# Attention scores of four heads in four row strips of TensorE, from q and k in two float32r parts, with one exponential a step

## The chip, the cores and the metric

The kernel runs on one NeuronCore of a Trainium2 chip. The metric is the device time of one execution in microseconds (us); lower is better. One profiled execution of the kernel before is at hand with its trace, and three timed runs.

## What is computed

A transformer block on x of 4 batches x 1024 tokens x 128 channels, in float32: layer norm, then the sum of x, a hyperbolic attention with 16 heads of 8 channels, and a mixture of 8 experts of which each token uses 2. Cut to what matters for the change:

```python
q = proj_h(v @ Wq.T)      # clip to +-5, channel 0 = sqrt(1 + sum of squares + EPS)
k = proj_h(v @ Wk.T)
vv = (v @ Wv.T)           # 16 heads x 8
sc = (-q0*k0 + sum_c q_c*k_c) / 8**0.5          # 1024 x 1024 for each batch and head
at = softmax(sc)
out = at @ vv
x = x + project(exp_map(mu, out @ Wo.T)) + moe(xn)   # top 2 of 8 experts, gate/up 352 wide
```

## The kernel before

**Tiling.** The 16 heads of a batch are four groups of four (HG = 4); 4 batches give 16 groups, two to an iteration, so there are 8 iterations of 32 steps. A step takes one group, 512 queries and 128 keys. TensorE makes the scores of the four heads (`scores`, L1219 to L1230), each 128 keys x 512 queries in a PSUM bank of its own, banks 0 to 3 (line L1228). ScalarE turns them into exponentials in SBUF, two activations of 1024 columns, for the heads 0, 1 and 2, 3 (L520 to L523). TensorE weighs v with the exponentials of the step before (`weigh`, L1205 to L1214, line L1211): four float32 matmuls of 9 columns each (8 channels and a row sum), one in each of four column strips of the array, into bank 4.

**What goes beside it.** Five stages follow each other: iteration 0 (with router logits, ranks and slots), iteration 1 (q, k, v of two half batches), iterations 2 to 5 (one half batch of q, k, v each and eight expert tiles), iteration 6 (seven expert tiles), iteration 7 (attention only). A list for each stage says at which step each job stands: `gate_up` (L1262 to L1278, line L1276: six float32r matmuls of 256 columns), "x" (2 transposes), "y" (12 matmuls, L1243), "o" (4 transposes of the sums), "vT", "qkv", "part", "aT", "proj". They share bank 7 (LENT) one after another. GU, the gate and up part, stands at 24 of 32 steps, "y" at 8.

**Order on the engines.** TensorE's order in a step is scores(st), weigh(st - 1), gate_up(st), the lent jobs of st. Scores of heads 0 and 1 of step st wait for the first exponential of step st - 1, those of heads 2 and 3 for the second (L1226), because the banks are the same. ScalarE's order is tanh of gate_up(st - 1), the two exponentials of st, then now and then a square, a root or a copy of the q, k split (L512 to L528).

**Precision of the scores.** q and k are split by VectorE and ScalarE into three bfloat16 parts (`split`, parts "first", "rest", "second", "last"), transposed by TensorE (`part_transposes`, 8 bfloat16 transposes a part, L1178) and stored to DRAM (`store_part`, L316 to L320). `load_stack` (L322 to L335) brings a group back as a stack: 72 rows (3 x 3 parts x 8 channels) of k repeated in one order and q in the other, plus zero rows up to 128, so one matmul over 128 rows gives all nine part products of one head. A stack is five DMAs on SP's queue, two of them sources repeated three times. Stack 1 of an iteration is loaded from step 1 on, stack 0 of the next iteration from step `late` on (26 in iterations 2 to 5), after the last part is stored.

**The end.** After the last "y" of iteration 6 (step 27) is stored, POOL gathers the experts' rows with 64 indirect DMAs (L451 to L455), two for each 128 tokens, while iteration 7 runs. VectorE adds them (`add_expert`, L956), the last batch after the last gather and after the last attention sums.

Of the kernel before, what the change touches and what calls it, by code (L numbers as in the profile page):

```python
# [42 lines left out]
HG = 4  # L43
NG = B * H // HG
GB = H // HG
NPART = 3
SROWS = NPART * NPART * DH
KROWS = P
# [40 lines left out]
class Stage:  # L89
# [33 lines left out]
    def use(self, kind, n=0):  # L123
# [5 lines left out]
    Stage(1, 2, qkv=((1, (2, 3, 4, 5, 6), (12, 14, 15)), (2, (11, 13, 15, 16, 18), (24, 25, 26))), late=27),  # L129
    Stage(2, 6, qkv=((2, (2, 4, 6, 10, 13), (19, 21, 24)),), wo=((-2, 28, 30),), ffn=FK, late=26),  # L130
# [4 lines left out]
SPLIT_ACT = {1: "squares", 3: "roots", 5: "first", 7: "second"}  # L135
SPLIT_DVE = {2: ("sums",), 4: ("time",), 6: ("rest",), 8: ("last",)}

SPLIT_ALONE = {1: ("squares", "sums"), 2: ("roots",), 4: ("time", "first"), 5: ("rest",), 6: ("second",), 7: ("last",)}
# [3 lines left out]
             + [("part", hb, t) for hb in range(HEAD_HB) for t in range(NPART)])  # L142
# [13 lines left out]
def block_program(nc, x, wqkv, wo, wr, wpack, out):  # L156
# [4 lines left out]
    qk_d = nc.dram_tensor("qk_parts", (2, B, GB, NPART, DH * HG, S), BF16, kind="Internal").ap()  # L161
# [6 lines left out]
    with ExitStack() as ctx:  # L168
        def sb(name, shape, dt=F32):
            return ctx.enter_context(nc.sbuf_tensor(name, shape, dt))  # L170
# [23 lines left out]
        identb = sb("identb", [P, P], BF16)  # L194
# [34 lines left out]
        partT_1 = ex[:].rearrange("p a h q -> p (a h q)").bitcast(BF16)[:, 0:NPART * 2 * HJ * P].rearrange(  # L229
# [16 lines left out]
        def bank(n, dt=F32):  # L246
# [5 lines left out]
        names = """consts x_loaded w_loaded zeros_set zero_filled vbuf_ones stacks_zero  # L252
# [5 lines left out]
            p0_ready rest_ready p1_ready p2_ready part_stored v_stored  # L258
# [9 lines left out]
        NSTACK = 1 + NPART + 1  # L268
# [31 lines left out]
        def _(sp):  # L300
# [15 lines left out]
            def store_part(b, half, t, src=partT):  # L316

                dst = qk_d.rearrange("w b g t n (a s) -> w b t a g n s", a=2)
                for w in range(2):
                    sp.dma_start(dst[w, b, t, half], src[:, t, w, :]).then_inc(s["part_stored"], 16)  # L320

            def load_stack(g, par):  # L322

                k_rows = qk_d.rearrange("w b g t n s -> w (b g) (t n) s").rearrange("w g (tc h) s -> w g tc (h s)", h=HG)
                q_rows = qk_d.rearrange("w b g t (c h) s -> w (b g) t c (h s)", h=HG)
# [26 lines left out]
            sp.wait_ge(s["stacks_zero"], 4)  # L352
# [51 lines left out]
        def _(pool):  # L404
# [3 lines left out]
            g.memset(identb[:], 0.0).then_inc(c, 1)  # L408
# [3 lines left out]
            pool.wait_ge(c, 5)  # L412
            eye = dict(compare_op=ALU.not_equal, fill=1.0, base=0, pattern=[[-1, P]], channel_multiplier=1)
            g.affine_select(out=ident[:], in_=ident[:], **eye).then_inc(c, 1)
            g.affine_select(out=identb[:], in_=identb[:], **eye).then_inc(c, 1)
# [11 lines left out]
            for i, stack in enumerate((kst[0], qst[0], kst[1], qst[1])):  # L427
                g.memset(stack[64:KROWS], 0.0).then_inc(s["stacks_zero"], 1)
                pool.wait_ge(s["stacks_zero"], i + 1)
# [29 lines left out]
        def _(act):  # L459
# [31 lines left out]
            def split(part, hb, qk=qk, rest=rest):  # L491
# [3 lines left out]
                elif part == "roots":  # L495
                    act.wait_ge(s["qkss_ready"], hb + 1)
                    A(qss[:], qss[:], ACT.Sqrt, bias=1.0 + EPS).then_inc(s["q0_ready"], 1)
                elif part == "first":
                    act.wait_ge(s["comp0"], affine(hb, 2, 2))
                    A(parts[:, 0], qk[:], ACT.Copy).then_inc(s["p0_ready"], 1)  # L500
                else:
                    act.wait_ge(s["rest_ready"], hb + 1)
                    A(parts[:, 1], rest[:], ACT.Copy).then_inc(s["p1_ready"], 1)

            for part, hb in (("squares", 0), ("roots", 0), ("first", 0), ("squares", 1), ("second", 0), ("roots", 1),
                             ("first", 1), ("second", 1)):
# [5 lines left out]
            def iteration(sg, it):  # L512
                for st in range(STEPS):
# [825 lines left out]
```

## Time and profile before

| | |
|---|---|
| median of 3 runs | 908.14 us (903.22 to 909.77) |
| span of the profiled execution | 903.9 us |
| TensorE matmul busy | 765.8 us, 85% |
| TensorE weight load busy | 328.4 us, 36% |
| ScalarE busy | 584.6 us, 65% |
| VectorE busy | 494.1 us, 55% |
| GpSimd busy | 150.5 us, 17% |

Busy times of matmuls overlap (they are pipelined and their ends are modelled), so a step is better read from the starts of its first matmuls than from busy time. The rows in the groups below have the start of a piece of work in us from the start of the span, then its length.

### The profile page before, as it was taken

The page shows a single profiled execution, that of the slowest core. Times are in us where ns is not written, and L with a number is a line of the kernel's source. Part 1 is how long each engine was busy: PE and PEld are TensorE (multiplying, and loading weights), DVE is VectorE, ACT ScalarE, POOL GpSimd, SP SyncE. Part 2 cuts the span into 40 slices and gives each one's busy share as a digit, 9 for nine tenths or more (in the row PEclk, how much of TensorE's full clock was granted, in tenths as well). Part 3 has the DMA queues.
Part 4 walks back from the last instruction along what each step waited for, and adds up shares of the span by engine and source line. Part 5 has one row for each costly group of instructions (what it writes and reads, how often), then busy time and mean ns, then how long its engine had stood idle before and what let it go on. Part 6 is the DMA issues. An engine that isn't in the chain of part 4 may idle for free.

```text
span 903.9 us, 14421 instructions
## 1 busy us (share of the span) xinstructions
PE 765.8 (85%) x4932; PEld 328.4 (36%) x4932; DVE 494.1 (55%) x1315; ACT 584.6 (65%) x684; POOL 150.5 (17%) x152
## 2 busy tenths in 40 slices
PE   1623998999749999799998999899998989999961
PEld 0310331222124445354453455444444444431211
DVE  7683266176215664456654565455663776527537
ACT  1312778877626786468765687566975767789850
POOL 7000006776000000000000000000000000057770
PEclk9955999999969999899998999989999989999985
DMA  3024302223412223221232223322234220132320
GB/s 105 26 74 184 158 29 75 93 90 105 155 63 78 80 97 115 100 97 55 96 120 104 81 86 99 119 80 73 86 107 131 96 70 11 51 94 77 97 76 23
DMA packets 39366, 80.31 MB, mean 89 GB/s; under 512 B 5152, under 2 KB 27680, under 8 KB 37024
## 3 DMA queue, kind: packets, MB, share of 16 engines
q1 hardware_dynamic: 35232, 71.42, 22.9%
q0 software_dynamic: 4096, 8.40, 3.1%
q8 instruction: 23, 0.38, 0.2%
q14 instruction: 15, 0.12, 0.0%
HBM read 54.63 MB, written 25.17 MB: 88 GB/s over the span
## 4 chain that ended last, share of the span: by engine, by line
PE 57%; DMA 15%; DVE 11%; POOL 7%; ACT 4%; issue 4%; SPq 3%; POOLq 0%; DVEq 0%
PE ps L1211 17%; PE ps L1228 16%; DMA vst<-v_aug 10%; PE ps L1276 10%; PE ps L1243 5%; PE ps L1148 4%; POOL v_all L453 3%; POOL xn_all L453 3%; ACT ex L522 3%; PE ps L1172 3%; DMA qk_parts<-partT 3%; SPq L331 2%; DVE xn_all L612 1%; PE ps L1178 1%; DMA qk_parts<-ex 1%
## 5 line engine op out<-in xcount | busy, mean ns | idle before, releaser
L522 ACT ACTIVATE ex<-ps 128x1024 f32<-128x1024 f32 x512 | 496.5, 1022 | 207.4 <-PE ps L1228 205.9
L1228 PE MATMUL ps<-qst,kst 128*128 128x512 bf16 x1024 | 279.4, 390 | 63.8 <-DMA vst<-v_aug 60.5
L1211 PE MATMUL ps<-ex,vst 128*9 128x512 f32 x2048 | 272.8, 605 | 4.3 <-DVE osb L1012 4.0
L1228 PEld LDWEIGHTS ps<-qst,kst 128*128 128x128 bf16 x1024 | 87.3, 100 | 208.9 <-ACT ex L522 88.7
L453 POOL DMA_INDIRECT xn_all<-expert_out,slot x32 | 31.7, 989 | 586.1 <-DMA expert_out<-ys_s 576.7
L1276 PE MATMUL ps<-xs_hi,w_hi 128*128 128x256 f32 (+1 forms) x234 | 77.0, 329 | 5.8 <-DVE xs_hi L1055 3.8
L1276 PEld LDWEIGHTS ps<-xs_hi,w_hi 128*128 128x128 f32 (+1 forms) x234 | 42.0, 180 | 106.9 <-issue 82.8
L1012 DVE COPY osb<-ps 128x512 f32<-128x512 f32 x32 | 22.1, 691 | 97.3 <-PE ps L1211 97.3
L1211 PEld LDWEIGHTS ps<-ex,vst 128*9 128x9 f32 x2048 | 30.4, 88 | 116.6 <-issue 107.0
L444 POOL DMA_INDIRECT expert_in<-xn_all,slot x64 | 64.1, 1001 | 42.1 <-DVE slot L832 22.9
L518 ACT ACTIVATE th<-ps 128x256 f32<-128x256 f32 (+1 forms) x117 | 44.9, 383 | 40.1 <-PE ps L1276 40.1
L1276 PE MATMUL ps<-xs_lo,w_hi 128*128 128x256 f32 (+1 forms) x234 | 66.0, 282 | 0.0
L1276 PE MATMUL ps<-xs_hi,w_lo 128*128 128x256 f32 (+1 forms) x234 | 65.9, 281 | 0.0
L1243 PE MATMUL ps<-w_ex,hT 128*128 128x128 f32 (+1 forms) x468 | 60.6, 280 | 0.3
L1243 PEld LDWEIGHTS ps<-w_ex,hT 128*128 128x128 f32 (+1 forms) x468 | 56.7, 194 | 5.3 <-issue 5.3
L1101 DVE SCALAR_TENSOR_TENSOR hT<-ga,ps 128x256 f32<-128x256 f32 (+1 forms) x117 | 49.1, 420 | 4.1
L1063 DVE COPY ys_s<-ps 128x256 f32<-128x256 f32 x39 | 16.6, 425 | 61.2 <-PE ps L1243 61.2
L1039 DVE TENSOR_TENSOR w_lo<-w_ex,w_hi 128x256 fp32r<-128x256 f32 (+1 forms) x117 | 47.1, 403 | 4.0
L1098 DVE SCALAR_TENSOR_TENSOR ga<-th,ps 128x256 f32<-128x256 f32 (+1 forms) x117 | 47.9, 409 | 0.1
L1276 PEld LDWEIGHTS ps<-xs_hi,w_lo 128*128 128x128 f32 (+1 forms) x234 | 42.4, 181 | 0.0
L1276 PEld LDWEIGHTS ps<-xs_lo,w_hi 128*128 128x128 f32 (+1 forms) x234 | 42.2, 180 | 0.2 <-DVE xs_lo L1057 0.2
L1016 DVE RECIPROCAL orec<-ps 128x16 f32<-128x16 f32 x32 | 8.2, 257 | 55.2 <-PE ps L1148 55.2
(185 smaller groups left out, 635.0 us busy)
## 6 DMA issues: line engine op xcount, KB each, us to landing
w_ex<-wpack SPq DMA_DIRECT2D x39, 544.0 KB, 3.3
kst<-qk_parts SPq DMA_DIRECT2D x16, 576.0 KB
qst<-qk_parts SPq DMA_DIRECT2D x48, 192.0 KB
qk_parts<-partT SPq DMA_DIRECT2D x42, 128.0 KB
xs_s<-expert_in SPq DMA_DIRECT2D x39, 128.0 KB, 3.4
expert_out<-ys_s SPq DMA_DIRECT2D x39, 128.0 KB, 1.7
expert_in<-w_ex SPq DMA_DIRECT2D x9, 512.0 KB, 7.5
v_aug<-vbuf SPq DMA_DIRECT2D x8, 288.0 KB, 2.5
```

The lines of the kernel that those rows point to most:

```text
L444: g.indirect_dma_start(xs_d, bass.IndirectOffsetOnAxis(ap=slot[k][:, t:t + 1], axis=0), rows[:, t, :], None).then_inc(s["scattered"], 16)
L453: g.indirect_dma_start(dst[:].rearrange("p b j d -> p (b j) d")[:, t, :], None, ys_d, bass.IndirectOffsetOnAxis(ap=slot[k][:, t:t + 1], ax ...
L518: A(th[0:m, n % 2, :], bank(GU_BANK + n % 2)[0:m, 0:ST], ACT.Tanh, scale=0.5).then_inc(s["tanh_done"], 1)
L522: A(ex[:, st % 2, 2 * hp:2 * hp + 2, :], ps[:, 2 * hp:2 * hp + 2, :], ACT.Exp, scale=DH ** -0.5, bias=SHIFT).then_inc(s["exp_done"], 1)
L1039: V.tensor_tensor(w_lo[:, n % 3, :, 0:m], w, w_hi[:, n % 3, :, 0:m].bitcast(F32), ALU.subtract).then_inc(s["w_split"], 1)
L1098: V.scalar_tensor_tensor(out=ga[0:m, n % 2], in0=th[0:m, n % 2], scalar=1.0, in1=gu[0:m, 0:ST], op0=ALU.add, op1=ALU.mult).then_inc(s["gat ...
L1101: V.scalar_tensor_tensor(out=hT[0:m, n // 3 % 2, n % 3], in0=ga[0:m, n % 2], scalar=0.5, in1=gu[0:m, ST:2 * ST], op0=ALU.mult, op1=ALU.mul ...
L1148: last = nc.tensor.transpose(dst[:, j * P:(j + 1) * P], src[:, j, :], ident[:])
L1211: last = M(bank(O_BANK)[32 * h:32 * h + VA, :], vst[par][:, kb, h * VA:(h + 1) * VA], ex[:, st % 2, h, :], start=(kb == 0), stop=(kb == JT ...
L1228: last = M(ps[:, h, :], kst[par][:, h, kb * P:(kb + 1) * P], qst[par][:, h, qh * QH:(qh + 1) * QH], start=True, stop=True)
L1243: last = M(bank(LENT)[:, j * P:(j + 1) * P], hT[0:m, n % 2, c, j * P:(j + 1) * P], w_ex[n % TB][0:m, 2 * I + c * P:2 * I + (c + 1) * P], s ...
L1276: last = M(bank(GU_BANK + n % 2)[0:m, u * ST:(u + 1) * ST], w, rows, start=(i == 0), stop=(i == 2))
```

## The change

- q and k are split into two parts, float32r: the high part is the PSUM result of a float32 transpose copied to float32r, the low part is the difference (`read_part`). The bfloat16 parts, their copies and differences ("first", "rest", "second", "last") and the third part are gone.
- A head's stack has 2 x 2 parts x 8 channels = 32 rows. The four heads of a group lie in the partitions 0 to 31, 32 to 63, 64 to 95 and 96 to 127, and each head's matmul reads its 32 rows only. One wait on `exp_done` stands ahead of the four matmuls and one signal behind them.
- One activation of 128 x 2048 a step takes the place of two of 128 x 1024.
- A stack is 13 DMAs (8 for k, 4 for q, 1 for v) in place of 5; every source of k and q is repeated twice in place of three times. A part's store is laid out by heads.
- The steps of "qkv" and "part" and of the stack load (`late`) are earlier: 23 in place of 27 in iteration 1, 18 in place of 26 in iterations 2 to 5.
- The columns of q and k are no longer interleaved by channel, and POOL no longer zeroes the rows 64 to 127 of the stacks.

```diff
-NPART = 3
+NPART = 2
+KH = NPART * NPART * DH
-    Stage(1, 2, qkv=((1, (2, 3, 4, 5, 6), (12, 14, 15)), (2, (11, 13, 15, 16, 18), (24, 25, 26))), late=27),
-    Stage(2, 6, qkv=((2, (2, 4, 6, 10, 13), (19, 21, 24)),), wo=((-2, 28, 30),), ffn=FK, late=26),
+    Stage(1, 2, qkv=((1, (2, 3, 4, 5, 6), (11, 12)), (2, (10, 13, 14, 15, 16), (21, 22))), late=23),
+    Stage(2, 6, qkv=((2, (2, 3, 4, 6, 9), (15, 17)),), wo=((-2, 28, 30),), ffn=FK, late=18),
...
-        qst = [sb(f"qst{k}", [KROWS, HG, S], BF16) for k in range(2)]
-        kst = [sb(f"kst{k}", [KROWS, HG, S], BF16) for k in range(2)]
+        qst = [sb(f"qst{k}", [P, S], F32R) for k in range(2)]
+        kst = [sb(f"kst{k}", [P, S], F32R) for k in range(2)]
...
-                sp.dma_start(kst[par][0:SROWS].rearrange("r h s -> r (h s)"),
-                             k_rows[1, bass.ds(g, 1)].to_broadcast((NPART, NPART * DH, HG * S))
-                             ).then_inc(stack_loaded[par], 16)
-                for r in range(NPART):
-                    rows = slice(NPART * DH * r, NPART * DH * (r + 1))
-                    sp.dma_start(qst[par][rows].rearrange("r h s -> r (h s)"),
-                                 q_rows[0, g, r:r + 1].to_broadcast((NPART, DH, HG * S))
+                for i in range(HG * NPART):
+                    rows = slice(NPART * DH * i, NPART * DH * (i + 1))
+                    sp.dma_start(kst[par][rows].bitcast(F32), k_rows[1, g, i:i + 1].to_broadcast((NPART, DH, S))
+                                 ).then_inc(stack_loaded[par], 16)
+                for h in range(HG):
+                    rows = slice(KH * h, KH * (h + 1))
+                    sp.dma_start(qst[par][rows].bitcast(F32), q_rows[0, g, h:h + 1].to_broadcast((NPART, NPART * DH, S))
...
-                    for hp in range(2):
-                        act.wait_ge(s["scores_ready"], affine(it, 2 * STEPS, 2 * st + hp + 1))
-                        A(ex[:, st % 2, 2 * hp:2 * hp + 2, :], ps[:, 2 * hp:2 * hp + 2, :], ACT.Exp,
-                          scale=DH ** -0.5, bias=SHIFT).then_inc(s["exp_done"], 1)
+                    act.wait_ge(s["scores_ready"], affine(it, STEPS, st + 1))
+                    A(ex[:, st % 2], ps[:, 0:HG, :], ACT.Exp, scale=DH ** -0.5, bias=SHIFT).then_inc(s["exp_done"], 1)
...
+            def read_part(src, hb, w, partT=partT):
+
+                V.tensor_copy(partT[:, 0, w], src).then_inc(s["part_hi"], 1)
+                dve.wait_ge(s["part_hi"], affine(hb, 2, w + 1))
+                V.tensor_tensor(partT[:, 1, w], src, partT[:, 0, w].bitcast(F32), ALU.subtract
+                                ).then_inc(s["lent_read"], 1)
...
-                    for hp in range(2):
-                        if st or sg.carry:
-                            pe.wait_ge(s["exp_done"], affine(it, 2 * STEPS, 2 * st + hp - 1))
-                        for h in (2 * hp, 2 * hp + 1):
-                            last = M(ps[:, h, :], kst[par][:, h, kb * P:(kb + 1) * P],
-                                     qst[par][:, h, qh * QH:(qh + 1) * QH], start=True, stop=True)
-                        last.then_inc(s["scores_ready"], 1)
+                    if st or sg.carry:
+                        pe.wait_ge(s["exp_done"], affine(it, STEPS, st))
+                    for h in range(HG):
+                        rows = slice(KH * h, KH * (h + 1))
+                        last = M(ps[:, h, :], kst[par][rows, kb * P:(kb + 1) * P],
+                                 qst[par][rows, qh * QH:(qh + 1) * QH], start=True, stop=True)
+                    last.then_inc(s["scores_ready"], 1)
```

## Rows read from the trace of the kernel before

**Rows 1.** The page, busy us and share of the span of each engine.

```profile
PE 765.8 (85%) x4932; PEld 328.4 (36%) x4932; DVE 494.1 (55%) x1315; ACT 584.6 (65%) x684; POOL 150.5 (17%) x152
```

**Rows 2.** Chain that ended last, in order: start us, us, what.

```profile
56.70 7.86 DMA qk_parts<-ex
...
82.85 1.05 PE ps L1228 x2
...
245.22 14.68 DMA vst<-v_aug
...
695.76 1.89 PE ps L1228 x4
...
790.40 7.00 DMA expert_out<-ys_s
...
899.51 1.22 DVE x_all L946
```

**Rows 3.** Waits: engine line, for whom, us in total, times, longest us.

```profile
PE ps L1228 <- DMA vst<-v_aug: 60.5, 6, 28.3
```

**Rows 4.** Timeline, first scores of iteration 2: start us, us, engine, line, form, count, wait.

```profile
260.03 1.89 PE L1228 MATMUL ps<-qst,kst 128*128 128x512 bf16 x4 [16.21 <-DMA vst<-v_aug]
```

**Rows 5.** Timeline, steps of iteration 0, columns as in rows 4.

```profile
92.33 1.04 PE L1228 MATMUL ps<-qst,kst 128*128 128x512 bf16 x4
...
92.97 3.88 ACT L522 ACTIVATE ex<-ps 128x1024 f32<-128x1024 f32 x4 [0.27 <-PE ps L1228]
...
94.27 1.30 PE L1228 MATMUL ps<-qst,kst 128*128 128x512 bf16 x4
...
96.48 1.04 PE L1228 MATMUL ps<-qst,kst 128*128 128x512 bf16 x4
```

**Rows 6.** Timeline of the first step, where TensorE waits for ScalarE.

```profile
83.92 1.94 ACT L522 ACTIVATE ex<-ps 128x1024 f32<-128x1024 f32 x2 [30.50 <-PE ps L1228]
...
85.91 0.13 PEld L1228 LDWEIGHTS ps<-qst,kst 128*128 128x128 bf16 x2 [0.78 <-ACT ex L522]
```

**Rows 7.** Timeline of one step of iteration 3 with gate and up, and its neighbours.

```profile
460.59 1.50 PE L1243 MATMUL ps<-w_ex,hT 128*128 128x128 f32 x12
...
461.93 1.03 PE L1228 MATMUL ps<-qst,kst 128*128 128x512 bf16 x4
...
462.88 1.04 PE L1211 MATMUL ps<-ex,vst 128*9 128x512 f32 x8
...
463.86 0.39 PE L1276 MATMUL ps<-xs_hi,w_hi 128*128 128x256 f32 x1
464.08 0.28 PE L1276 MATMUL ps<-xs_hi,w_lo 128*128 128x256 f32 x1
464.20 0.28 PE L1276 MATMUL ps<-xs_lo,w_hi 128*128 128x256 f32 x1
...
464.69 0.60 PE L1148 MATMUL ps<-ident,rows 128*128 128x128 f32 x4
...
465.12 1.03 PE L1228 MATMUL ps<-qst,kst 128*128 128x512 bf16 x4
```

**Rows 8.** Windows, matmuls of line L1211 alone, 0.04 us wide.

```profile
93.29:93.33 0.04, 0.04 (x4) 0.04 (x8) 1.00 1.48 614
```

**Rows 9.** Groups by line and form between 478.37 and 587.37 us, split work.

```profile
L723 DVE TENSOR_TENSOR parts<-rest,parts 128x1024 bf16<-128x1024 f32 x1 | 1.2, 1218 | 0.0
```

**Rows 10.** Windows: us, busy of PE, PEld, DVE, ACT, POOL, PEclk, DMA share, GB/s.

```profile
60.00:64.00 4.00, 0.00 (x0) 0.00 (x0) 3.69 (x29) 0.00 (x0) 0.00 (x0) 0.50 0.27 96
...
470.00:474.00 4.00, 4.00 (x31) 2.47 (x31) 1.43 (x3) 2.36 (x3) 0.00 (x0) 1.00 0.19 80
```

**Rows 11.** Timeline of the end: last attention sums, last batch's first addition.

```profile
872.40 0.69 DVE L1012 COPY osb<-ps 128x512 f32<-128x512 f32 x1 [4.36 <-PE ps L1211]
...
881.37 1.14 DVE L956 SCALAR_TENSOR_TENSOR x_all<-xn_all,c_w,x_all 128x128 f32<-128x128 f32 x4 [8.28 <-DMA v_all<-expert_out,slot]
```

**Rows 12.** Windows, columns as in rows 10: an idle gap of TensorE in iteration 0.

```profile
145.00:150.00 5.00, 1.76 (x12) 0.30 (x12) 3.87 (x16) 3.73 (x5) 3.78 (x5) 0.90 0.17 57
```

More of the change, by code:

```diff
@@ L133 @@
 ]
-SPLIT_ACT = {1: "squares", 3: "roots", 5: "first", 7: "second"}
-SPLIT_DVE = {2: ("sums",), 4: ("time",), 6: ("rest",), 8: ("last",)}
-SPLIT_ALONE = {1: ("squares", "sums"), 2: ("roots",), 4: ("time", "first"), 5: ("rest",), 6: ("second",), 7: ("last",)}
+SPLIT_ACT = {1: "squares", 3: "roots"}
+SPLIT_DVE = {2: ("sums",), 4: ("time",)}
+SPLIT_ALONE = {1: ("squares", "sums"), 2: ("roots",), 4: ("time",)}
 HEAD_HB = 2
 HEAD_USES = ([u for hb in range(HEAD_HB) for u in [("vT", hb, 0)] + [("qkv", hb, j) for j in range(HJ)]]
-             + [("part", hb, t) for hb in range(HEAD_HB) for t in range(NPART)])
+             + [("part", hb, w) for hb in range(HEAD_HB) for w in range(2)])
 RANK_AT = 17
@@ L494, in split @@
                     A(rest[:], qk[:], ACT.Square).then_inc(s["qksq_ready"], 1)
-                elif part == "roots":
+                else:
                     act.wait_ge(s["qkss_ready"], hb + 1)
                     A(qss[:], qss[:], ACT.Sqrt, bias=1.0 + EPS).then_inc(s["q0_ready"], 1)
[L498 to L506, printed above, removed]
+            for part, hb in (("squares", 0), ("roots", 0), ("squares", 1), ("roots", 1)):
                 if part == "squares":
@@ L701, in split @@
                 elif part == "roots":
-                    q_and_k = qss[:].rearrange("p n h -> p (n h)")
                     dve.wait_ge(s["qkss_ready"], hb + 1)
-                    root(q_and_k, q_and_k, root_tmp, 1.0 + EPS).then_inc(s["q0_ready"], 1)
-                elif part == "first":
-                    dve.wait_ge(s["comp0"], affine(hb, 2, 2))
-                    V.tensor_copy(parts[:, 0], qk[:]).then_inc(s["p0_ready"], 1)
-                elif part == "second":
-                    dve.wait_ge(s["rest_ready"], hb + 1)
-                    V.tensor_copy(parts[:, 1], rest[:]).then_inc(s["p1_ready"], 1)
+                    root(qss[:], qss[:], root_tmp, 1.0 + EPS).then_inc(s["q0_ready"], 1)
                 elif part == "sums":
@@ L752, in _ @@
                 head_use("qkv", 1, j)
-            split("rest", 0)
             head_use("part", 0, 0)
             split("sums", 1, qk_1, rest_1)
-            split("last", 0)
             head_use("part", 0, 1)
             split("time", 1, qk_1, rest_1)
-            head_use("part", 0, 2)
-            split("rest", 1, qk_1, rest_1)
             head_use("part", 1, 0)
-            split("last", 1, qk_1, rest_1)
             head_use("part", 1, 1)
-            head_use("part", 1, 2)
             dve.wait_ge(s["lent_read"], len(HEAD_USES))
@@ L1172, in qkv, with part_transposes @@
                 return M(dst[:, 0:3 * D], rT[:, j * P:(j + 1) * P], wqkv_s[:], start=True, stop=True)
-            def part_transposes(dst, t, hb):
-                pe.wait_ge(s[f"p{t}_ready"], hb + 1)
-                for w in range(2):
-                    for j in range(HJ):
-                        last = nc.tensor.transpose(dst[:, (w * HJ + j) * P:(w * HJ + j + 1) * P],
-                                                   parts[:, t, j, w * D:(w + 1) * D], identb[:])
-                return last
+            def part_transposes(dst, w, hb, qk=qk):
+                pe.wait_ge(s["comp0"], affine(hb, 2, w + 1))
+                return transposes(dst, qk[:, :, w * D:(w + 1) * D], HJ)
             for u, (kind, hb, n) in enumerate(HEAD_USES):
@@ L1194, in _ @@
                 else:
-                    last = part_transposes(bank(dst, BF16), n, hb)
+                    last = part_transposes(bank(dst), n, hb, (qk, qk_1)[hb])
                 last.then_inc(s["lent_written"], 1)
```

74 lines of the change are left out of this document (27 added, 47 removed).

## The prediction

> **What bounds the kernel now.** I read the page first: no engine is full, TensorE has 85% of the span, ScalarE 65% [rows 1]. The chain that ended last [rows 2] gives the frame. The steps run from 82.85 to the end, in front of them and after iteration 1 stands a stack load, and at the end the last expert store, the gathers and the epilogue. Then the timelines, one light step and one full one.
>
> In a light step ScalarE sets the pace: 1.94 and 2.21 us from scores to scores, mean 2.07, while the exponentials run back to back [rows 5]. TensorE writes the banks of heads 0 and 1 while ScalarE reads those of 2 and 3, so neither waits long for the other.
>
> In iterations 2 to 5 TensorE sets it: scores 461.93 to 462.88 (0.95), weigh to 463.86 (0.98), gate and up to 464.69 (0.83), four transposes to 465.12 (0.43), and a "y" costs 1.34 (460.59 to 461.93) [rows 7]. These four iterations take (695.76 - 260.03) / 4 = 108.9 us each [rows 2, 4]. TensorE also stands still for 60.5 us on stack loads, 28.3 of it ahead of the first step [rows 3] and 16.2 ahead of iteration 2 [rows 4], which leaves 4 for each iteration after that.
>
> **The new step on TensorE.** The four scores now use 32 rows each. The nearest row is weigh, four heads in four column strips: all four are in flight 0.04 us after the first started [rows 8], and four float32 matmuls of 512 columns end in 0.98 [rows 7]. A score matmul streams 512 columns in about 0.215 (four and a change of strips in 0.95). If row strips behave like column strips, the four take 0.215, not 0.86. Two costs come on top. A float32r weight load delays its matmul: gate and up's first matmul starts 0.22 ahead of the second, the second 0.12 ahead of the third, so 0.10 to 0.11 [rows 7]. And each change of the array's partition costs about 0.1 (0.95 less 0.86; weigh's 0.98 less 0.85, four passes of 0.215 rounded); there are now two around the scores. I take 0.11 + 0.215 + 0.21 = 0.54 in place of 0.95. From above: if only the weight loads go one after another, 3 x 0.11 more, 0.87; if the matmuls do too, 3 x 0.215 more than 0.54, 1.19.
>
> The Trainium skill (TensorEngine Tiling (Array Packing), Key Properties) says that different tiles can load weights and multiply in parallel, and that changing the tiling mode drains the engine. By the first sentence the step has the 0.54, by the second each of the two changes costs something; the full step gives that as 0.1 [rows 7]. No row of before shows a row strip.
>
> **The new loop through ScalarE.** This is the price of the change. With one wait and one exponential, scores(st + 1) can't start before exp(st) has wholly ended, so their times add. Wake-up of TensorE after an exponential: 83.92 + 1.94 = 85.86 to 85.91, 0.05 [rows 6]. From the start of the scores to ScalarE's start: 0.64 for two matmuls [rows 5], so 0.43 for one or for four together, plus 0.11 for the weight load: 0.54. The exponential: two of 1024 take 1.94 with their overlap; 1024 columns add at most 0.93 (half of the pair's pitch) and the second start-up goes, so 1.88. Sum 2.47 a step, against 2.07. Bounds: with serial weight loads 2.79, with serial matmuls 3.11.
>
> **Light steps.** Iterations 0 and 1 take 260.03 - 82.85 = 177.2 [rows 2, 4], less the stall of 16.2 = 161 for 64 steps, of which 132.5 is ScalarE's 2.07 and 28.5 comes from logits, projections, table loads and VectorE. In the new loop TensorE is free for 2.47 - 0.54 - 0.98 = 0.95 of each step, so small jobs hide; I keep 14 of the 28.5: 64 x 2.47 + 14 = 172.
>
> **Full steps.** An iteration of 2 to 5 by the same sum: 13 steps have at most gate and up or an "x" and stay at the loop's 2.47 (0.54 + 0.98 + 0.83 = 2.35 fits) = 32.1; seven have gate and up and "y": 2.35 + 1.34 = 3.69, 25.8; the other 12 have one or two jobs of 0.43 or so, mean 0.6, 2.95, 35.4. Together 93.3. ScalarE's square and root with two table loads stand in the loop now: 1.8 (estimate). VectorE's waits: 2 (estimate). That is 97 in place of 108.9, which held some 4 of stall and 2 of slow clock behind it. A split operation removed is 1.2 [rows 9] on engines that don't bound; two float32 reads replace three bfloat16 ones, about even, so I count the split at nothing; without that cover it is some 2 us an iteration, for the better.
>
> **Stack loads.** While a stack load is alone, 0.19 of the DMA engines move 80 GB/s [rows 10], that is 3 of 16, and the sources are repeated three times. The stores, whose outermost count is 4, show 0.27. So I take the outermost count as the number of engines: the new sources have 2, so 53 GB/s for 1.05 MB, 19.7 us, where 1.18 MB at 80 GB/s take 14.7, the 14.68 of the chain [rows 2]. With first issue to landing some 3.5 more (estimate), 23. Bounds: 18 if it still used three, 7 if all.
>
> The Trainium skill (DMA: Bandwidth & Descriptors, Why a DMA increments its semaphore by 16 and not by 1) has it that a DMA from SP uses the largest number up to 16 that divides the slowest dimension of both sides. By it the load has 2 engines and the stores 16; this trace agrees for 3 and 4.
>
> Where does it show? Ahead of step 0: stores on more engines land some 5 sooner than the 7.86 [rows 2], the head has fewer operations on its chain (3), the load is 5 longer: 3 us sooner, 79.5. Behind iteration 1: the last part stands 4 steps earlier (10 us), the store lands 5 sooner, the load is 5 longer: a stall of 16.2 - 10 - 5 + 5 = 6. Iterations 2 to 5: loaded from step 18 on, 14 steps or 40 us for 23, no stall. Thirteen issues of some 0.7 us block SP's queue for 9 us or more; expert stores and tile loads behind them have ten steps of room.
>
> **The end.** The gathers start when the last store of iteration 6 lands: 790.40 + 7.00 [rows 2]. From there 84 us to the last addition's start, 881.37, and 22.5 to the end [rows 11]: 106.5 in all. That store waits behind the stack load issued at step 24, 7 us now, about 13 then (23 less 10). Attention runs beside it and ended at 872.4, 9 before the gathers; iteration 7 at 2.47 loses those 9.
>
> **Sum.** 79.5 + 172 + 6 = 257.5 for iteration 2. Four iterations at 97: 645.5, plus 2 for a slow clock in the first: 647.5. Iteration 6: now about 91 to the last "y" store's issue at 790.40 less 695.76 = 94.6; the same saving a step, less because of VectorE's epilogue: 86. So 733.5, landing 13 later 746.5, end 746.5 + 106.5 = 853. Attention: iteration 6 ends at about 743, + 32 x 2.47 + 7 = 829, against 830.5 for the gathers: a tie. In the profile's time 853 for 903.9; the median of the runs lies 4 above the profiled execution, so I forecast 857.
>
> **Rivals.**
> - *Weight loads of the strips one after another* (18%). For it: gate and up's loads come 0.12 apart [rows 7]. Loop 2.79, hold 0.87: 64 x 0.32 = 20 before iteration 2, less the stall of 6; 0.32 x 32 = 10 for each of five iterations, 50; iteration 7 becomes the end, 10 more. 853 + 14 + 50 + 10 = 927, but less where small jobs hide again, some 10: about 920.
> - *The strips don't overlap at all* (9%), the other side: the four matmuls take 3 x 0.215 more than one. Place: every step; loop 3.11, longer than both 2.07 and the mean full step saved. 0.64 x 64 = 41 - 6, five iterations 18 each = 90, iteration 7 20: about 998. From 2.47 to 3.11 the time goes from 853 to 998, 145 for 0.64; the 51 gained at 2.47 are spent 0.22 later, so it decides from a loop of 2.7 on. Against it: the four column strips [rows 8].
> - *The clock falls in light steps* (8%). TensorE is then busy some 1.5 of 2.47; in before its clock fell to 0.90 only where it had 1.76 busy in 5 us with a long gap [rows 12]. At the lower level (1.2 GHz) the scores take 0.3 more: 2.77 in three iterations, 10, 10 and 10: about 883.
> - *Stack loads late* (8%). If they take 30 and not 23, the stalls ahead of steps 0 and iteration 2 and the last store grow by 7 each: about 875.
> - *The shape holds* (57%): 857, range 832 to 885.
>
> The range holds the first, third and fourth cases and most of the serial weight loads: 832 to 922. A difference of 1% is about what these runs can tell. Under 899: the likeliest, clock and load cases and a small part of weight loads, 0.76. Within 1%: 0.07. Over 917: 0.17.
>
> **What would show it.** The step: four score matmuls starting within 0.05 us, one exponential of 1.88, light steps of 2.47 in place of 1.94 and 2.21; weight loads apart by 0.11 mean the first rival, matmuls apart by 0.215 the second. Full steps with "y" at 3.7. Stack loads at a DMA share of 0.13 and 53 GB/s. No wait for a stack in iterations 3 to 6. Iterations of 97. The last store landing 13 after its issue, attention and gathers ending together. Wrong it would be if the light step is far from 2.47, or if VectorE, at 55% of a longer span, becomes what full steps wait for.

## The result and the profile after

| | before | after |
|---|---|---|
| median of 3 runs | 908.14 us (903.22 to 909.77) | 883.36 us (883.29 to 884.83) |
| span of the profiled execution | 903.9 us | 881.6 us |
| ratio after / before | | 0.974 (0.9699 to 0.978) |

The kernel is faster by 24.8 us. The forecast was 857, a gain of 51: half of it did not come. In profile time 881.6 stands against the 853 of the sum, so 28.6 us are to be found. Of the 22.3 us that were gained in profile time, 13.6 lie ahead of the first step (82.85 to 69.25).

First the page of the kernel after: busy time of each engine (section 1), and the costliest groups around the scores (section 5: busy us, mean ns | idle before, who ended it).

```profile
PE 664.5 (75%) x4804; PEld 296.8 (34%) x4804; DVE 462.9 (53%) x1303; ACT 557.6 (63%) x416; POOL 134.0 (15%) x146
...
L505 ACT ACTIVATE ex<-ps 128x2048 f32<-128x2048 f32 x256 | 480.8, 1878 | 251.8 <-PE ps L1190 250.2
L1190 PE MATMUL ps<-qst,kst 32*128 32x512 f32 x1024 | 138.0, 528 | 136.5 <-ACT ex L505 84.7
```

TensorE's share went from 85% to 75% [rows 1] and ScalarE's hardly moved. No engine is near full, and the two of them now wait for each other: ScalarE 250 us for scores, TensorE 85 us for the exponential. Two light steps of iteration 0 in the timeline show how that looks; [rows 5] are the same of before.

```profile
181.18 1.88 ACT L505 ACTIVATE ex<-ps 128x2048 f32<-128x2048 f32 x1 [0.61 <-PE ps L1190]
...
183.11 0.51 PE L1190 MATMUL ps<-qst,kst 32*128 32x512 f32 x4 [0.42 <-ACT ex L505]
183.55 0.12 PEld L1173 LDWEIGHTS ps<-ex,vst 128*9 128x9 f32 x8 [0.24 <-issue]
183.55 1.04 PE L1173 MATMUL ps<-ex,vst 128*9 128x512 f32 x8
183.67 1.88 ACT L505 ACTIVATE ex<-ps 128x2048 f32<-128x2048 f32 x1 [0.61 <-PE ps L1190]
```

From exponential to exponential 183.67 - 181.18 = 2.49: 1.88 of work, 0.05 until the scores start (183.06 to 183.11), 0.56 until ScalarE starts. The score matmuls hold TensorE for 0.44 (183.11 to 183.55), where they held it for 0.95. That all four start together is seen in a window 0.04 us wide (score matmuls and their weight loads alone: busy and count of PE, of PEld, clock, DMA share, GB/s):

```profile
183.11:183.15 0.04, 0.04 (x4) 0.04 (x4) 1.00 0.26 102
```

Ahead of the steps there is a difference that the prediction has no term for. In the kernel before, the last eight operations of the layer norm on VectorE run beside GpSimd's zeroing of the stacks (timeline):

```profile
7.16 3.51 POOL L428 MEMSET qst<- 64x4096 bf16 x1
7.18 11.86 DVE L612 TENSOR_SCALAR xn_all<-x_all,mv,c_rstd 128x128 f32<-128x128 f32 x8
```

and in the kernel after, without the zeroing:

```profile
7.20 2.14 DVE L594 TENSOR_SCALAR xn_all<-x_all,mv,c_rstd 128x128 f32<-128x128 f32 x8
```

The same work takes 11.86 us beside memsets on GpSimd, four of 3.5 us and one of 1.0 without a gap (3.59 to 18.89), and 2.14 without them. That is 9.7 of the 13.6 us, and it has nothing to do with the scores. The two variants below of the kernel before show 11.86 and 11.98, the seven of the changed kernel 2.14. No run takes the zeroing away alone.

Now the stack loads, in windows of 4 us (busy of PE, PEld, DVE, ACT, POOL, then clock, DMA share, GB/s):

```profile
249.00:253.00 4.00, 0.00 (x0) 0.00 (x0) 0.00 (x0) 0.00 (x0) 0.00 (x0) 0.50 0.13 53
225.00:229.00 4.00, 3.19 (x28) 0.85 (x24) 0.55 (x2) 3.20 (x2) 0.00 (x0) 1.00 0.99 289
```

The first is the load alone: 0.13 of the DMA engines, 2 of 16, at 53 GB/s, where [rows 10] had 3 at 80. By the Trainium skill (DMA: Bandwidth & Descriptors, Why a DMA increments its semaphore by 16 and not by 1) the engines are the largest number up to 16 that divides the slowest dimension of both sides; this trace has 2 for a source repeated twice. The second is four expert tiles arriving at once.

From TensorE's timeline, the end of iteration 1 and the start of iteration 2, which answers to [rows 4]:

```profile
234.59 0.80 PE L1190 MATMUL ps<-qst,kst 32*128 32x512 f32 x4 [1.00 <-ACT ex L505]
235.31 1.90 PE L1173 MATMUL ps<-ex,vst 128*9 128x512 f32 x8
237.37 0.80 PE L1190 MATMUL ps<-qst,kst 32*128 32x512 f32 x4 [0.16 <-ACT ex L505]
...
257.45 0.80 PE L1190 MATMUL ps<-qst,kst 32*128 32x512 f32 x4 [15.47 <-DMA vst<-v_aug]
```

Two things: TensorE stands 15.5 us for a stack, where 6 were forecast, and the steps here are 2.78 long (234.59 to 237.37), the scores 0.72 (to 235.31): the clock is at 0.50 of full, the lower level, in this step (window 234.59:237.37). The whole run's waits for a stack and for an expert store:

```profile
PE ps L1190 <- DMA vst<-v_aug: 49.6, 3, 29.8
...
DVE ys_s L1030 <- DMA expert_out<-ys_s: 17.2, 4, 4.9
```

The second row is new: VectorE waits once in each of iterations 2 to 5. In iteration 5 it looks like this. SP's queue and VectorE in the timeline:

```profile
638.07 6.54 SPq L325 DMA_DIRECT2D kst<-qk_parts  x8
...
641.33 0.42 DVE L1030 COPY ys_s<-ps 128x256 f32<-128x256 f32 x1 [3.06 <-PE ps L1205]
...
644.80 3.08 SPq L329 DMA_DIRECT2D qst<-qk_parts  x4
...
663.55 0.42 DVE L1030 COPY ys_s<-ps 128x256 f32<-128x256 f32 x1 [4.08 <-DMA expert_out<-ys_s]
```

and in the chain that ended last (start us, us, what), between the last store of parts ahead of iteration 2 and the last expert store of iteration 6, which answers to 790.40 in [rows 2]:

```profile
227.81 6.33 DMA qk_parts<-partT
...
648.60 14.85 DMA expert_out<-ys_s
...
762.18 12.98 DMA expert_out<-ys_s
```

The expert rows are ready at 641.8, but SP is still issuing the stack's DMAs, so their store is issued at about 648.6, and it lands at 663.4, 15 after its issue and just behind the stack, whose load takes 23 from 638.1. The buffer stays taken until then, and the next "y" copy, the step after and its scores wait.

Last, a full step in which two jobs share bank 7, from the timeline of iteration 5:

```profile
581.50 0.81 PE L1138 MATMUL ps<-wqkv_s,rT 128*128 128x384 f32 x2
...
582.44 0.42 DVE L670 TENSOR_SCALAR qk<-ps 128x256 f32<-128x256 f32 x1 [1.18 <-PE ps L1138]
582.78 0.28 DVE L671 COPY vbuf<-ps 128x128 f32<-128x128 f32 x1
...
583.12 0.44 PE L1114 MATMUL ps<-ident,xs_s 128*128 128x128 f32 x2 [0.81 <-DVE vbuf L671]
...
583.48 0.51 PE L1190 MATMUL ps<-qst,kst 32*128 32x512 f32 x4
```

The two transposes of "x" take 0.36, but they wait 0.81 for VectorE's two reads of the "qkv" result, because both jobs use the same bank, and the scores come after them.

The end of the kernel, DVE in the timeline, answers to [rows 11]:

```profile
858.54 0.69 DVE L979 COPY osb<-ps 128x512 f32<-128x512 f32 x1 [6.19 <-PE ps L1173]
...
859.44 1.14 DVE L923 SCALAR_TENSOR_TENSOR x_all<-xn_all,c_w,x_all 128x128 f32<-128x128 f32 x4 [0.21 <-DMA v_all<-expert_out,slot]
```

Attention's last sums and the gathers end within 1 us of each other: the tie that was forecast, 29 us later.

The ledger, in profile time (starts of first scores; the last store by its landing):

| | forecast | measured | miss |
|---|---|---|---|
| first step | 79.5 | 69.25 | -10.3 |
| 64 light steps with their other work | 172 | 173.4 (257.45 - 69.25 - 14.8) | +1.4 |
| stall ahead of iteration 2, beyond a step | 6 | 14.8 (17.3 - 2.5) | +8.8 |
| iterations 2 to 5 | 390 | 416.5 (673.95 - 257.45) | +26.5 |
| iteration 6 to the landing of its last store | 99 | 101.2 (762.18 + 12.98 - 673.95) | +2.2 |
| landing to the end | 106.5 | 106.4 | 0 |

### The profile page after: what moved, and what is told of

It reads as the page before. It is cut to its first block, busy times and chain, and to the rows that moved or that the text cites. A ratio compares the mean times of both kernels' runs of the same rounds, so it can differ in the third digit from the quotient of the medians.

```text
span 881.6 us, 13830 instructions
## 1 busy us (share of the span) xinstructions
PE 664.5 (75%) x4804; PEld 296.8 (34%) x4804; DVE 462.9 (53%) x1303; ACT 557.6 (63%) x416; POOL 134.0 (15%) x146
## 4 chain that ended last, share of the span: by engine, by line
PE 32%; ACT 17%; DMA 15%; DVE 14%; issue 8%; POOL 7%; SPq 6%; DVEq 0%; POOLq 0%; ACTq 0%
ACT ex L505 15%; DMA expert_out<-ys_s 8%; PE ps L1190 7%; PE ps L1238 7%; PE ps L1173 6%; SPq L325 4%; PE ps L1205 4%; POOL v_all L444 4%; PE ps L1114 3%; DMA vst<-v_aug 3%; POOL xn_all L444 3%; PE ps L1138 2%; DMA qk_parts<-partT 2%; SPq L329 2%; DVE hT L1067 2%
## 5 line engine op out<-in xcount | busy, mean ns | idle before, releaser
L505 ACT ACTIVATE ex<-ps 128x2048 f32<-128x2048 f32 x256 | 480.8, 1878 | 251.8 <-PE ps L1190 250.2
L1173 PE MATMUL ps<-ex,vst 128*9 128x512 f32 x2048 | 285.2, 630 | 1.3 <-ACT ex L505 1.0
L1190 PE MATMUL ps<-qst,kst 32*128 32x512 f32 x1024 | 138.0, 528 | 136.5 <-ACT ex L505 84.7
L1190 PEld LDWEIGHTS ps<-qst,kst 32*128 32x128 f32 x1024 | 52.0, 193 | 249.8 <-ACT ex L505 173.2
L444 POOL DMA_INDIRECT xn_all<-expert_out,slot x32 | 30.5, 954 | 577.6 <-DMA expert_out<-ys_s 568.1
L435 POOL DMA_INDIRECT expert_in<-xn_all,slot x64 | 61.8, 965 | 42.5 <-DVE slot L799 23.3
```

What stands on the lines that cost most here:

```text
L435: g.indirect_dma_start(xs_d, bass.IndirectOffsetOnAxis(ap=slot[k][:, t:t + 1], axis=0), rows[:, t, :], None).then_inc(s["scattered"], 16)
L444: g.indirect_dma_start(dst[:].rearrange("p b j d -> p (b j) d")[:, t, :], None, ys_d, bass.IndirectOffsetOnAxis(ap=slot[k][:, t:t + 1], ax ...
L505: A(ex[:, st % 2], ps[:, 0:HG, :], ACT.Exp, scale=DH ** -0.5, bias=SHIFT).then_inc(s["exp_done"], 1)
L1173: last = M(bank(O_BANK)[32 * h:32 * h + VA, :], vst[par][:, kb, h * VA:(h + 1) * VA], ex[:, st % 2, h, :], start=(kb == 0), stop=(kb == JT ...
L1190: last = M(ps[:, h, :], kst[par][rows, kb * P:(kb + 1) * P], qst[par][rows, qh * QH:(qh + 1) * QH], start=True, stop=True)
```

## Experiments

The kernel before gave a median of 908.9 to 909.5 on the chips of these runs, and all ratios are to it. "Steps" are the distances from one first score matmul to the next, worked out from TensorE's timeline.

**1. The same stack loaded by all engines** (`a1_engines`). The repeated sources go; each of 20 DMAs reads 16 rows or 8, so its outer dimension is 16 or 8.

```diff
-                for i in range(HG * NPART):
-                    rows = slice(NPART * DH * i, NPART * DH * (i + 1))
-                    sp.dma_start(kst[par][rows].bitcast(F32), k_rows[1, g, i:i + 1].to_broadcast((NPART, DH, S))
+                for h in range(HG):
+                    sp.dma_start(kst[par][KH * h:KH * h + half].bitcast(F32), rows_of[1, g, h]
+                    for t in range(NPART):
+                        rows = slice(KH * h + half + DH * t, KH * h + half + DH * (t + 1))
+                        sp.dma_start(kst[par][rows].bitcast(F32), one_part[1, g, NPART * h + 1 - t]
+                    for r in range(NPART):
+                        rows = slice(KH * h + half * r, KH * h + half * (r + 1))
+                        sp.dma_start(qst[par][rows].bitcast(F32), rows_of[0, g, h]
```

> The changed kernel with the stack's 12 DMAs of k and q written as 20 without a repeated dimension (16 rows from 16, or 8 from 8), so that the outermost count of both sides is 16 or 8; k's rows lie in another order of the same part products. Theory: the loads ran on 2 of 16 engines (53 GB/s) because that count was 2. Then a load is bound by its issues, 21 x 0.6 = 12 to 14 us in place of 23: first step at about 60 in place of 69.25, the 15 us ahead of iteration 2 down to 6, no wait of VectorE for an expert store in step 27 (1.7 an iteration), the 3 ahead of iteration 7 gone: 883 - 9 - 9 - 7 - 3 = 855. Rival: the load is bound by its number of DMAs or by DRAM, then 21 DMAs are no faster than 13: 883 or more.

Measured: 846.17 us, ratio 0.9294 (0.9262 to 0.9325), 37 less than the change as it stands. The load's window, columns as above:

```profile
48.00:52.00 4.00, 0.00 (x0) 0.00 (x0) 3.52 (x22) 0.00 (x0) 0.00 (x0) 0.50 0.51 129
```

and TensorE's timeline, the first scores of iterations 0 and 2:

```profile
55.55 0.80 PE L1193 MATMUL ps<-qst,kst 32*128 32x512 f32 x4 [16.65 <-DMA vst<-v_aug]
...
232.56 0.50 PE L1193 MATMUL ps<-qst,kst 32*128 32x512 f32 x4 [1.72 <-DMA vst<-v_aug]
```

The first stack is there after 10 us of loading, not 23, so the steps start 13.7 sooner; the wait ahead of iteration 2 falls from 15.5 to 1.7; and iterations 3 and 4 take 101.3 instead of 103.0 and 104.4 (2 to 5 together 407.3 instead of 416.5), with step 28 at 2.76 in place of 4.42. No expert store waits behind a stack any more. The end changes hands: the last store lands earlier, and now the exponentials of iteration 7 end the chain. So the load on two engines cost 37 us, more than the whole gain of the change, and 9 more than the 28 that were expected.

**2. The jobs of q, k, v spread as before** (`a2_spread`).

```diff
-    Stage(2, 6, qkv=((2, (2, 3, 4, 6, 9), (15, 17)),), wo=((-2, 28, 30),), ffn=FK, late=18),
+    Stage(2, 6, qkv=((2, (2, 4, 6, 10, 13), (19, 21)),), wo=((-2, 28, 30),), ffn=FK, late=22),
```

> The changed kernel with the old steps of iterations 2 to 5: qkv at 2, 4, 6, 10, 13 and the parts at 19 and 21, the stack load at 22, so no step has two jobs for the one lent bank. Theory: in steps 3, 9 and 17 TensorE stood about 1.1 each for VectorE to read the first job's result before the second job could write the bank. Without it 3.4 less for each of four iterations, 14: 869. Rival: VectorE as a whole is what full steps wait for, so the waits only move to other steps: 880 to 885.

Measured: 871.36 us, 0.9592 (0.9569 to 0.9614), 12 less. Iteration 3 takes 99.3 us. Of its steps:

```
step              3     9    13    16    17    28    31
after, it. 5    4.47  4.47  3.92  4.76  4.27  4.42  3.33
a2_spread       2.80  2.76  2.96  3.66  3.92  2.76  5.56
a4_both, it. 5  2.80  2.77  2.97  3.66  3.92  2.76  3.33
```

Of the three steps with two lent jobs, 3 and 9 shrink by 1.7 each and 17 by 0.35; the moved jobs cost 0.7 again in step 10 and 0.3 in 19 and 21. Steps 13 and 16 have at most one job and gain for other reasons. From iteration 5 of the change, ScalarE's timeline, then TensorE's:

```profile
612.50 1.28 ACT L488 ACT_TABLE_LOAD   x1
...
614.12 1.28 ACT L502 ACT_TABLE_LOAD   x1
```

```profile
617.62 0.50 PE L1190 MATMUL ps<-qst,kst 32*128 32x512 f32 x4 [1.53 <-ACT ex L505]
...
625.99 0.38 PE L1238 MATMUL ps<-xs_hi,w_hi 128*128 128x256 f32 x1 [1.03 <-DVE hT L1067]
```

The scores of step 14 wait 1.53 for an exponential that stands behind ScalarE's root and its two table loads. With the old steps the root falls into step 16 beside "y", which stays at 3.66, so it costs nothing there. In step 16 of the change gate and up wait 1.03 for VectorE, which has just read the "part" of step 15. Step 28's 1.7 is the wait for the expert store, which moves with the load to the last step. Part of the gain is given back: the load, four steps later, makes the last step wait for the stack (5.56). The same edit is worth 20 us where the load is fast (experiment 6 against 1).

**3. Two exponentials of 1024 instead of one of 2048** (`a3_two_exps`): the rest of the change stays.

```diff
-                    act.wait_ge(s["scores_ready"], affine(it, STEPS, st + 1))
-                    A(ex[:, st % 2], ps[:, 0:HG, :], ACT.Exp, scale=DH ** -0.5, bias=SHIFT).then_inc(s["exp_done"], 1)
+                    for hp in range(2):
+                        act.wait_ge(s["scores_ready"], affine(it, 2 * STEPS, 2 * st + hp + 1))
+                        A(ex[:, st % 2, 2 * hp:2 * hp + 2, :], ps[:, 2 * hp:2 * hp + 2, :], ACT.Exp,
+                          scale=DH ** -0.5, bias=SHIFT).then_inc(s["exp_done"], 1)
```

> The changed kernel with the row strips kept, but again two waits and two exponentials of 1024 a step, two strips each. Theory: the one exponential adds its 1.88 to 0.61 of waking and scores, 2.49 a light step; with halves ScalarE never waits and a light step is back at 2.0 to 2.1, while TensorE's hold for the scores grows from 0.43 to 0.6 or 0.7. 64 x 0.4 = 26 ahead of iteration 2, part of it lost again to the stack load and the scatters there; full steps about even or 1 to 4 an iteration less; the end is held by the gathers. 860 to 868. Rival: the loop through ScalarE is hidden behind loads and VectorE: 878 or more.

Measured: 870.16 us, 0.9578 (0.955 to 0.9606), 13 less. ScalarE's rows in a light stretch:

```profile
120.65 3.77 ACT L506 ACTIVATE ex<-ps 128x1024 f32<-128x1024 f32 x4
...
124.59 3.77 ACT L506 ACTIVATE ex<-ps 128x1024 f32<-128x1024 f32 x4 [0.16 <-PE ps L1193]
```

Two steps in 3.94, so 1.97 in place of 2.49: the overlap that the one exponential gave up is worth 0.5 a light step. In iteration 7 much of that shows (70.2 us to its last scores in place of 79.8). Before iteration 2 the steps take only 15.4 less, as other jobs fill them, and of these 4.9 are spent waiting, since the stack comes no sooner: the wait grows from 15.5 to 20.4 and iteration 2 starts at 246.70, 10.8 earlier. In full iterations it is even: light steps fall to 1.8, but the steps with "y" grow from 3.66 to 4.4, so TensorE's queue sets the pair.

**4. One wait and one exponential in the kernel before** (`b1_one_exp`), the same edit the other way, with 128-row bfloat16 scores.

> The kernel before (bfloat16 parts, 128 rows, no strips) with one wait and one exponential of 2048 columns a step, nothing else changed. Theory: its loop is 0.05 + three matmuls at 0.215 + 0.43 + 1.88 = 3.0 a light step against 2.07, full steps below 3.0 are lifted to it: 64 x 0.93 = 60, about 8 for each of five iterations, 20 more in the last: about 1020 (1000 to 1030). It gives what the strips are worth by themselves, since the changed kernel differs from it by the strips, the split and the steps. Rival: one exponential costs only its own 0.4 whatever the scores take: 935.

Measured: 973.27 us, 1.0709 (1.0687 to 1.0732). A light step, in ScalarE's and TensorE's timeline:

```profile
102.56 1.88 ACT L521 ACTIVATE ex<-ps 128x2048 f32<-128x2048 f32 x1 [1.13 <-PE ps L1225]
104.49 0.55 PEld L1225 LDWEIGHTS ps<-qst,kst 128*128 128x128 bf16 x4 [1.92 <-ACT ex L521]
...
105.57 1.88 ACT L521 ACTIVATE ex<-ps 128x2048 f32<-128x2048 f32 x1 [1.13 <-PE ps L1225]
```

The loop is the sum again: 1.88 + 0.05 + 1.08 = 3.01. The time fell short of the forecast at two places. Iterations 2 to 5 went up by only 2.6 to 3.4 us, to 111 to 113, where 8 were expected: most full steps were already longer than 3.0 on TensorE's side and hide the loop. Iterations 0 and 1 together went up by 31.6 where 60 were expected, as small jobs hide in the longer steps and the wait for the stack falls from 16.2 to 9.4. So the one exponential alone costs 64 us here, and what the change put beside it (row strips, two parts, no zeroing beside the layer norm, less its own load and schedule) brings 90.

**5. All score matmuls in one strip** (`a7_same_strip`): each reads the rows 0 to 31, so that the four share one strip. This kernel leaves out the scores of three heads and makes those of head 0 four times.

```diff
-                        rows = slice(KH * h, KH * (h + 1))
+                        rows = slice(0, KH)
```

> The changed kernel with all four score matmuls reading the rows 0 to 31, the first strip, so the scores are those of head 0 four times and the other heads' are left out. Everything else, the instructions' sizes and the loads too, is the same. Theory: strips are what lets the four run at once; in one strip they follow each other at 0.215, so a light step is 0.05 + 0.11 + 3 x 0.215 + 0.43 + 1.88 = 3.1 and TensorE's hold for the scores about 1.1. Ahead of iteration 2 64 x 0.6 less most of the 15 us stall, 25; iterations 2 to 5 from 104 to 117; the last one 20: about 985, near b1_one_exp's 973. Rival: the short contraction of 32 rows is what is cheap, not the strip: 883.

Measured: 1093.17 us, 1.2059 (1.1979 to 1.2138). TensorE's timeline of a full step, then the same scores in windows 0.04 to 0.23 us wide, then a light step in iteration 0:

```profile
641.88 1.20 PE L1190 MATMUL ps<-qst,kst 32*128 32x512 f32 x4
643.00 1.05 PE L1173 MATMUL ps<-ex,vst 128*9 128x512 f32 x8
```

```profile
641.88:641.92 0.04, 0.04 (x1) 0.04 (x1) 1.00 0.00 0
641.92:642.15 0.23, 0.23 (x1) 0.23 (x2) 1.00 0.00 0
```

```profile
86.13 2.07 PE L1190 MATMUL ps<-qst,kst 32*128 32x512 f32 x4
88.13 1.90 PE L1173 MATMUL ps<-ex,vst 128*9 128x512 f32 x8
90.17 2.07 PE L1190 MATMUL ps<-qst,kst 32*128 32x512 f32 x4
```

One matmul starts where four started, and the scores hold TensorE for 1.12 instead of 0.44. The light-type step at full clock is 3.16, 0.67 above 2.49, where three more passes of 0.215 make 0.645: the strips overlap wholly, and the second rival, had it been true, would have had this step (its 3.11). The time went beyond the forecast for another reason. Light steps here are mostly 4.04 (86.13 to 90.17, granted clock 0.50 in that window): the mean granted clock of iteration 0 is 0.56, where the change has 0.83, and iterations 0, 1 and 7 take 137, 131 and 126 us. In iterations 2 to 5, at full clock, the cost is 16 us each, near the 18 forecast for that rival.

**6. Load and schedule together** (`a4_both`, edits 1 and 2).

> The changed kernel with both edits of a1_engines and a2_spread. Theory: the waits for stack loads and those for the lent bank are separate costs and add: 846 less the 12 of a2_spread, 834; a little less if a2's late load (step 22) collides with nothing any more. Rival: both took away the same idle time, then 843 to 847.

Measured: 826.41 us, 0.9069 (0.9021 to 0.9117). This is 8 less than was expected. Iterations 3 to 5 take 96.3 us each. That is near the 97 of the forecast, though ScalarE's root, for which the 97 had a term, costs nothing in the old steps (experiment 2). The last step, 5.56 in experiment 2, is back at 3.33.

**7. The same with two exponentials everywhere** (`a5_all`), and **8. with two only in iterations 0, 1 and 7** (`a6_mixed`), to see where the overlap pays.

```diff
+        def exps(sg):
+            return 1 if sg.ffn else 2
...
-                    A(ex[:, st % 2], ps[:, 0:HG, :], ACT.Exp, scale=DH ** -0.5, bias=SHIFT).then_inc(s["exp_done"], 1)
+                    n = exps(sg)
+                    for hp in range(n):
+                        act.wait_ge(s["scores_ready"], exp_base(sg, it)(n * st + hp + 1))
+                        A(ex[:, st % 2, HG // n * hp:HG // n * (hp + 1), :], ps[:, HG // n * hp:HG // n * (hp + 1), :], ACT.Exp,
```

> a4_both with two waits and two exponentials of 1024 a step (as a3_two_exps). Theory: light steps fall from 2.49 to 2.0 in iterations 0, 1 and 7; in a1_engines the attention of iteration 7 ended last, so there it counts in full until the gathers are last. 834 - 10 ahead of iteration 2 - 6 at the end = 818. Rival: ahead of iteration 2 the scatters and tile loads hold it, and the end is the gathers: 830 or more.

> a4_both with two exponentials of 1024 in iterations 0, 1 and 7 and one of 2048 in iterations 2 to 6. Theory: in a3_two_exps steps with y took 4.4 in place of 3.66, others 1.8 in place of 2.49, about even; so a6_mixed is within 4 of a5_all, either way, and light steps alone carry the gain of the halves: 815 to 822. Rival: the halves help full steps too, then 5 or more slower than a5_all.

Measured: 804.78 (803.02 to 808.82), ratio 0.885 (0.8832 to 0.8869), and 804.88 (801.69 to 809.27), 0.8856 (0.8808 to 0.8903). Not told apart, so in iterations 2 to 6 the form of the exponential is indifferent (96.2 against 96.3 in iterations 3 to 5), and the 22 us against experiment 6 come from the light iterations, where 16 were expected: iteration 2 starts 14.1 earlier in experiment 8 and iteration 7 is 9.6 shorter. Both beat the change as it stands by 78.5 us.

**9. The faster load in the kernel before** (`b2_engines`): 3 DMAs of 24 rows for k, 9 of 8 rows for q, no repeated source.

```diff
-                sp.dma_start(kst[par][0:SROWS].rearrange("r h s -> r (h s)"),
-                             k_rows[1, bass.ds(g, 1)].to_broadcast((NPART, NPART * DH, HG * S))
+                    sp.dma_start(kst[par][rows].rearrange("r h s -> r (h s)"), k_rows[1, g]
...
+                    for u in range(NPART):
+                        rows = slice(NPART * DH * r + DH * u, NPART * DH * r + DH * (u + 1))
+                        sp.dma_start(qst[par][rows].rearrange("r h s -> r (h s)"), q_rows[0, g, r]
```

> The kernel before with its stack load written as 3 DMAs of 24 rows for k and 9 of 8 rows for q, none with a repeated dimension, so that more than 3 of the 16 engines carry them; the rest as before. Theory: 13 issues of 0.75, 10 us, and 12 with landing in place of 18: 6 sooner at the first step, 6 less of the 16 ahead of iteration 2, the 4 ahead of each iteration after that gone (20 with the slow clock behind them), the last store lands 5 sooner: 908 - 35 = 873. It tells how much of the step from 908 to 846 the strips are: 27. Rival: the load is bound elsewhere, 900 or more.

Measured: 866.14 us, 0.9533 (0.9501 to 0.9565), 43 less than before and 17 less than the change. This edit alone brings more than the whole change did. Of the 43, 24 us are in iterations 2 to 5 (102.4 each in place of 109) and only 1.7 at the first step, where 6 were expected. With loads on more engines in both, the change is worth 866 - 846 = 20 us; with its jobs spread as in the kernel before as well, 40; with two exponentials in the light iterations, 61.

About 25 us of each of these three figures stand ahead of the first step, which starts at 81.17 here and at 55.6 to 56.7 there: the layer norm without zeroing beside it (9.7), the shorter split and the other load. From the first step to the end this kernel takes 784.4 us, experiment 1 790.1, experiment 6 769.1 and experiment 8 748.6. So in the steps themselves the change as it was written, with one exponential and its jobs drawn together, gains nothing over the kernel before once both load their stacks fast.

## Why the prediction was wrong

**The new step on TensorE: right.** Hold 0.44 for 0.54, loop 2.49 for 2.47, exponential 1.88 as forecast. The loop of 2.49 and the window with four starts exclude the first two rivals (2.79 and 3.11), and experiment 5 shows that the strips' overlap is what makes it; by the sentence of the Trainium skill (TensorEngine Tiling (Array Packing), Key Properties) that tiles load and multiply in parallel the hold is this one, and that window agrees. The 0.1 for each change of partition was too much for this pair: by the prediction's pass and weight load, 0.215 + 0.11, 0.11 of 0.44 is left for both changes.

**Light steps: right in the sum, 173.4 for 172.** The third rival was true in part: about 11 steps of iteration 0 and 4 of iteration 1 ran at 2.78 (its 2.77), which is 15 x 0.29 = 4 us and not the 20 that it gave for these two.

**Start and stall: the load's 23 us was right (45.81 to 69.25), its place wrong at both ends.** It started 10 us sooner than I had it. The shorter split and the faster stores, counted at 3 and 5, were about right: from the end of the layer norm to the first issue of the load there are 45.5 us before and 36.5 after. What is missing is the layer norm's 9.7. "POOL no longer zeroes the rows" stands in the change, and I gave that line no price. Behind iteration 1 I took the store to land 5 sooner. VectorE's and SP's timelines show when the last part was ready and when its store was issued:

```profile
220.01 0.69 DVE L698 TENSOR_TENSOR partT<-ps,partT 128x512 fp32r<-128x512 f32 x1
...
227.09 1.32 SPq L317 DMA_DIRECT2D qk_parts<-partT  x2
```

The store stood behind four expert tiles on the same queue, which then kept 0.99 of the DMA engines busy (window 225:229), and it landed at 227.81 + 6.33 = 234.1, where the load could start: 14.8 for 6. That iteration 2 starts at 257.45, on the forecast 257.5, is luck: two errors cancel.

**The full steps: the step of the prediction that failed.** "The other 12 have one or two jobs of 0.43 or so, mean 0.6, 2.95" priced the lent jobs by TensorE's own time. In iteration 5 these 12 steps took 41.7 us, 3.47 each, where 35.4 and 2 for VectorE's waits had been counted. The 13 light ones took 34.4, for 32.1 and ScalarE's 1.8, and the seven with "y" 26.9 for 25.8; together 102.9 for 97. Two jobs in one step share bank 7, so the second waits for VectorE's reads of the first: 0.81 in the rows above, and steps of 4.3 to 4.5 where 3 to 3.7 had been counted. Step 16, 4.76, has one job but waits 1.03 for VectorE as well. The diff itself put the pairs together, when it moved the "qkv" steps from 2, 4, 6, 10, 13 to 2, 3, 4, 6, 9 and the last "part" to 17, beside an "o"; I read that edit only for the time by which it makes the load earlier, and gave it no price. With the old steps an iteration is 5 us shorter (experiments 1 and 6). Some 1.7 of these are ScalarE's square and root, which cost 0.46 + 1.43 = 1.9 in the change, forecast 1.8, and 0.2 with the old steps.

The second part is the sentence "expert stores and tile loads behind them have ten steps of room": a store in the middle of the load lands 15 after its issue and holds a buffer that is wanted after seven steps, 1.7 us an iteration (experiment 1).

Iterations 2 to 5 took 416.5 us, 407.3 with the fast load and 386.0 with the old steps as well: 9.2 for the load and 21.3 for the steps. The sum of these, 30.5, is more than the 26.5 of the ledger, since 386.0 lies 4 below the forecast 390, in which the square and root had 7 that the old steps mostly hide. So the rest of the sum was some 2 short in four iterations.

**The end: right.** 12.98 for 13, 106.4 for 106.5, and the tie. Iteration 6 was 2 longer.

**The rivals.** That the stacks are late had 8%, as "30 and not 23". The duration was right; late stacks and stores cost all the same, through queueing, and experiment 1 puts the whole of the slow load at 37 us. I had the 2 engines in the sum and never asked what the change would be worth without them.

**Open.** Why the clock of experiment 5 is lower in iteration 0 than the change's was not tried. That the zeroing is what makes the layer norm five times as long rests on the two forms of the kernel and not on a run with that line alone. How the 5 us of the old steps divide is read from the step lengths; no run moves one job at a time.

## What to carry to other kernels

When a job is moved to an earlier step, list what else stands in that step and which buffer they share: the price of the second is the reader's time, not its own. Price every line of a diff, the small ones too: here the zeroing on GpSimd that fell away was worth 9.7 us. When a change needs data earlier, look first at how many DMA engines carry it, by the DMA share of a window in which it is alone; writing a repeated source as several plain DMAs gave more here (37 and 43 us) than the whole change of the kernel. And one large activation in place of two halves saves start-ups only while the producer isn't waiting for its banks: in the loop it costs the overlap, 0.5 us a light step, and nothing where TensorE sets the step.

## What the runs showed of the hardware

- Four float32r matmuls of 32 rows and 512 columns in four row strips hold TensorE for 0.44 us, and in one strip for 1.12, at full clock.
- A DMA whose source is repeated twice moved 53 GB/s at a DMA share of 0.13, one repeated three times 80 at 0.19 [rows 10]; the same data in plain DMAs of 16 or 8 rows moved 129 at 0.51, and then the load goes at the pace of SP's issues, about 0.4 us a DMA (21 from 45.17 to 53.49 in experiment 1, landed at 55.55).
- Eight operations of VectorE on 128x128 float32 took 11.86 us beside memsets on GpSimd and 2.14 without them.
- In the light steps TensorE's clock was at its lower level part of the time (mean 0.83 in iteration 0 of the change), and more of it where the four matmuls shared a strip (0.56), though TensorE was busy for a larger part of each step. The rows are windows over iteration 0, with columns as above: first of the change,

```profile
69.25:157.95 88.70, 69.31 (x464) 21.30 (x465) 35.00 (x106) 62.98 (x36) 28.00 (x27) 0.83 0.27 103
```

then of experiment 5:

```profile
69.99:207.27 137.28, 130.32 (x465) 52.94 (x465) 35.10 (x106) 62.98 (x36) 41.45 (x41) 0.56 0.19 73
```
